# A gated FFN on TensorE: root of a tile one phase sooner, pairs to group 61, the last q in fp16 halves, idle bf16 products at the head

### What does this kernel compute?

```python
scale = cond @ norm_w.T + 1.0
ms = jnp.mean(x * x, axis=-1, keepdims=True)
h = x * (scale[:, None, :] * jax.lax.rsqrt(ms + EPS))
u = h @ up_w.T
val, gate = jnp.split(u, 2, axis=-1)
h = val * jax.nn.gelu(gate, approximate=False)
hq = h + jax.lax.stop_gradient(act_quant(h) - h)          # per token, to 127 steps of its largest
wq = down_w + jax.lax.stop_gradient(weight_quant(down_w) - down_w)   # to -1, 0, 1 times a mean
y = hq @ wq.T
return y + x
```

### What does the change do?

Four things. (1) ScalarE squares a tile's quarters one phase sooner, and GpSimd takes the root ahead of the low part of the sums and of `h_b`, instead of behind them. (2) Pairs go to group 61 (`W1` is 62), with the order of quantising and down products at the end fitted to it; the last two groups are plain. (3) The last group's q is written in fp16 in two halves of 512 columns, each transposed as soon as it is there, instead of int16, then a cast to bf16, then eight transposes. (4) Six fp32 transposes at the start become seven bf16 products of 512 columns on a constant tile that VectorE sets; four more of 256 columns stand between the first small products. What they write is never read.

```diff
--- before.py
+++ after.py
@@ -28,7 +28,7 @@
     XS, HS, QS, US, HA = 6, 3, 6, 3, 4
     DEQ = 16
 
-    W0, W1 = 12, 60
+    W0, W1 = 12, 62
     NP = (W1 - W0) // 2
     NPH = NJ * NP
     AS_HERE = (2, W1 - 2)
@@ -48,7 +48,7 @@
 
         if g < 8:
             return max(0, g - 2)
-        return min(G, g - 1 if g <= W1 else g)
+        return min(G, g - 1 if g < W1 else g)
 
     def downed(g):
 
@@ -93,10 +93,11 @@
             return ctx.enter_context(nc.semaphore(name))
 
         ident = sb("ident", [P, P], fp32)
-        ident_bf = sb("ident_bf", [P, P], bf16)
+        ident_16 = sb("ident_16", [P, P], fp16)
         ones = sb("ones", [P, P], fp32)
         half_neg = sb("half_neg", [P, NG], fp32)
         eps = sb("eps", [P, NG], fp32)
+        awake = sb("awake", [P, CW], bf16)
         table = sb("table", [P, 1], fp32)
         cn_sb = sb("cn_sb", [C, B + D], fp32)
         cond_sb, norm_sb = cn_sb[:, 0:B], cn_sb[:, B:B + D]
@@ -160,10 +161,9 @@
         trec = sb("trec", [P, 2], fp32)
         deq = sb("deq", [P, DEQ], fp32)
         q_grid = sb("q_grid", [P, 2, FF], fp16)
-        q_int = sb("q_int", [P, FF], int16)
-        q_bf = sb("q_bf", [P, FF], bf16)
+        q_last = sb("q_last", [P, FF], fp16)
         qT = sb("qT", [P, QS, NF, P], fp16)
-        qT_last = sb("qT_last", [P, NF, P], bf16)
+        qT_last = sb("qT_last", [P, NF, P], fp16)
         y_out = sb("y_out", [P, 2, NG, D], fp32)
 
         ps_gate = [pb(f"ps_gate{i}", [P, CW]) for i in range(US)]
@@ -173,6 +173,7 @@
         ps_grow = [ps_gate[0], ps_gate[1]]
         ps_cross = [ps_val[0], ps_val[1]]
         ps_first = [ps_gate[2], ps_val[2]]
+        u_last = unit(G - 1, NJ - 1)
         last_bank = {G - 3: ps_val[unit(G - 1, 0) % US], G - 2: ps_gate[unit(G - 1, 1) % US]}
 
         def y_bank(g):
...
...
@@ -505,9 +507,9 @@
             pool.wait_ge(const_ready, 4)
             nc.gpsimd.affine_select(out=ident[:, :], in_=ident[:, :], compare_op=ALU.not_equal, fill=1.0,
                                     base=0, pattern=[[-1, P]], channel_multiplier=1).then_inc(const_ready, 1)
-            nc.gpsimd.memset(tmax_last[:, :], QMIN).then_inc(identb_ready, 1)
+            nc.gpsimd.memset(tmax_last[:, :], QMIN).then_inc(ident16_ready, 1)
             pool.wait_ge(const_ready, 5)
-            nc.gpsimd.tensor_copy(ident_bf[:, :], ident[:, :]).then_inc(identb_ready, 1)
+            nc.gpsimd.tensor_copy(ident_16[:, :], ident[:, :]).then_inc(ident16_ready, 1)
             rms_of(0, 0, F32G)
             rms_of(0, F32G, NG)
             low_part(2)
@@ -541,10 +543,11 @@
                 else:
                     if i + 2 < NP:
                         own_low(i + 2)
+                    if g % NG == 3 and g // NG + 2 < NT:
+                        rms_of(g // NG + 2)
+                    if i + 2 < NP:
                         sums_low(i + 2)
                     h_b(p - 1)
-                    if g % NG == 3 and g // NG + 2 < NT:
-                        rms_of(g // NG + 2)
             h_b(NPH - 1)
             for g in range(W1, G - AHEAD):
                 low_part(g + AHEAD)
@@ -659,8 +662,8 @@
 
             def last_take():
                 act.wait_ge(last_turned[0], 1)
-                nc.scalar.copy(qT_last[:, 0:NF // NJ, :].rearrange("p f t -> p (f t)"),
-                               ps_gate[2][:, :].bitcast(bf16)[:, 0:CW]).then_inc(last_qT[0], 1)
+                nc.scalar.copy(qT_last[:, 0:NF // NJ, :].rearrange("p f t -> p (f t)").bitcast(int16),
+                               ps_gate[(u_last + 1) % US][:, :].bitcast(int16)[:, 0:CW]).then_inc(last_qT[0], 1)
 
             for n in range(F32G):
                 nc.scalar.dma_start(x_sb[:, 0, n, :], x_tiles[0, :, n * D:(n + 1) * D]).then_inc(x_first[n], 16)
@@ -741,7 +744,9 @@
                         sums_high(i + 2)
                     elif i + 2 == NP:
                         high_part(W1 + 1)
-                one_square(g // NG + 2, g % NG)
+                if p == 0:
+                    one_square(g // NG + 2, 0)
+                one_square((g + 1) // NG + 2, (g + 1) % NG)
             for g in range(W1, G + 1):
                 if W1 < g:
                     gelu(g - 1, 1)
@@ -952,10 +957,9 @@
 
                 g = G - 1
                 dve.wait_ge(trec_ready, g + 1)
-                nc.vector.tensor_scalar(q_int[:, :], act_h[:, g % HA, :, :].rearrange("p j c -> p (j c)"),
-                                        trec[:, g % 2:g % 2 + 1], 127.0, ALU.mult, ALU.mult).then_inc(qint_ready, 1)
-                dve.wait_ge(qint_ready, 1)
-                nc.vector.tensor_copy(q_bf[:, :], q_int[:, :]).then_inc(q_ready, 1)
+                for j in range(NJ):
+                    nc.vector.tensor_scalar(q_last[:, j * CW:(j + 1) * CW], act_h[:, g % HA, j, :], trec[:, g % 2:g % 2 + 1],
+                                            127.0 * GRID, ALU.mult, ALU.mult).then_inc(q_half, 1)
 
             def sum_y(g):
                 t, n = g // NG, g % NG
@@ -984,7 +988,7 @@
 
             def last_group():
                 g, i = G - 1, (G - 1) % 2
-                dve.wait_ge(identb_ready, 1)
+                dve.wait_ge(ident16_ready, 1)
                 dve.wait_ge(h_ready, unit(G - 1, 0) + 1)
                 nc.vector.tensor_reduce(tmax_last[:, 0:1], act_h[:, g % HA, 0, :], AX.X, ALU.max,
                                         apply_absolute_value=True).then_inc(last_max, 1)
@@ -998,8 +1002,8 @@
                 dequant_scale(g)
                 sum_y(g - 4)
                 dve.wait_ge(last_turned[1], 1)
-                nc.vector.tensor_copy(qT_last[:, NF // NJ:NF, :].rearrange("p f t -> p (f t)"),
-                                      ps_gate[0][:, :].bitcast(bf16)[:, 0:CW]).then_inc(last_qT[1], 1)
+                nc.vector.tensor_copy(qT_last[:, NF // NJ:NF, :].rearrange("p f t -> p (f t)").bitcast(int16),
+                                      ps_gate[(u_last + 2) % US][:, :].bitcast(int16)[:, 0:CW]).then_inc(last_qT[1], 1)
                 sum_y(g - 3)
                 sum_y(g - 2)
                 sum_y(g - 1)
@@ -1015,13 +1019,14 @@
                 nc.vector.reciprocal(drec[:, :], dmean[:, :]).then_inc(drec_ready, 1)
                 nc.vector.tensor_copy(dunit[:, 0:1], dmean[:, :])
                 nc.vector.tensor_scalar(dunit[:, 1:2], dmean[:, :], comp[:, 1, GATE:GATE + 1], None, ALU.mult)
-                chain(nc.vector.tensor_scalar(dunit[:, 2:3], dmean[:, :], 1.0 / 127.0, None, ALU.mult))
+                chain(nc.vector.tensor_scalar(dunit[:, 2:3], dmean[:, :], 1.0 / (127.0 * GRID), None, ALU.mult))
 
             def ternary_down_weights():
                 dve.wait_ge(dwint_ready, 1)
                 nc.vector.tensor_scalar(dw_q[:, :, :], dw_int[:, :, :], 1.0, -1.0, ALU.min, ALU.max)\
                     .then_inc(dw_ready, 1)
 
+            nc.vector.memset(awake[:, :], 1.0).then_inc(awake_ready, 1)
             dve.wait_ge(cond_loaded, 16)
             nc.vector.tensor_copy(cond_rep[:, :, :], cond_sb[:, 0:BT].unsqueeze(2).broadcast_to([C, BT, SP_B]))\
                 .then_inc(rep_ready, 1)
@@ -1107,22 +1112,25 @@
                     scale_h(g + AHEAD)
                 if g > W1:
                     combine(g - 1, 1)
+                sum_downed(g)
                 quantise_step(g)
-                sum_downed(g)
                 combine(g, 0)
             last_group()
 
         @block.tensor
         def _(pe):
-            def keep_awake(n):
+            def keep_awake(n, cols):
                 for _ in range(n):
-                    nc.tensor.transpose(ps_awake[:, 0:P], ident[:, :], ident[:, :])
+                    nc.tensor.matmul(ps_awake[:, 0:cols], awake[:, 0:P], awake[:, 0:cols], start=True, stop=True)
 
             def first_scale():
                 for k in range(KD):
                     ins = nc.tensor.matmul(ps_scaleT[:, k * BT:(k + 1) * BT], norm_sb[:, k * P:(k + 1) * P],
                                            cond_sb[:, 0:BT], start=True, stop=True)
+                    if k < KD - 1:
+                        keep_awake(1, CW // 2)
                 ins.then_inc(scaleT_summed, 1)
+                keep_awake(1, CW // 2)
 
             def turn_x(g):
                 pe.wait_ge(x_first[g], 16)
@@ -1270,14 +1278,14 @@
                     ins.then_inc(last_half, 1)
 
             def last_turn():
-                pe.wait_ge(identb_ready, 2)
+                pe.wait_ge(ident16_ready, 2)
                 pe.wait_ge(gelu_ready, unit(G - 1, NJ - 1) + 1)
-                pe.wait_ge(q_ready, G)
                 for j in range(NJ):
-                    bank = (ps_gate[2], ps_gate[0])[j][:, :].bitcast(bf16)
+                    pe.wait_ge(q_half, j + 1)
+                    bank = ps_gate[(u_last + 1 + j) % US][:, :].bitcast(fp16)
                     for f in range(NF // NJ):
                         c = j * CW + f * P
-                        ins = nc.tensor.transpose(bank[:, f * P:(f + 1) * P], q_bf[:, c:c + P], ident_bf[:, :])
```

(11 more changed lines are left out.)

### Where does the old version spend its time?

One profiled execution on the slowest core, in us unless ns is written; L12 is line 12 of the kernel. 1 busy time (PEld: TensorE's weight loads), 2 busy tenths in 40 slices (PEclk: granted clock), 3 DMA queues, 4 the chain that ended last, 5 costly groups with the idle time before them and its releaser, 6 DMA issues.

```text
span 381.3 us, 6502 instructions
## 1 busy us (share of the span) xinstructions
PE 373.3 (98%) x1928; PEld 190.9 (50%) x1928; DVE 317.8 (83%) x618; ACT 266.5 (70%) x484; POOL 198.2 (52%) x274
## 2 busy tenths in 40 slices
PE   7999999999999999999999999999999999999996
PEld 4444455555544555454455545454554545454555
DVE  3699799968889887888989788898879889878876
ACT  3556876658878787787778778777877877765221
POOL 2158712454576666657666665766666566633100
PEclk9999999999999999999999999999999999999999
DMA  7255466487964848496584968756494756553533
GB/s 254 100 165 113 110 112 139 116 203 95 199 134 117 162 95 195 96 206 127 129 146 100 193 99 213 120 131 158 88 191 98 160 117 141 104 105 80 111 93 129
DMA packets 127931, 51.91 MB, mean 136 GB/s; under 512 B 119512, under 2 KB 123416, under 8 KB 127896
## 3 DMA queue, kind: packets, MB, share of 16 engines
q1 hardware_dynamic: 127608, 51.24, 62.6%
q10 hardware_dynamic: 288, 0.26, 0.2%
HBM read 13.60 MB, written 8.52 MB: 58 GB/s over the span
## 4 chain that ended last, share of the span: by engine, by line
PE 91%; DVE 5%; DMA 1%; issue 1%; ACT 0%; DVEq 0%; SPq 0%; ACTq 0%
PE ps_y L1304 13%; PE ps_gate L1169 12%; PE ps_gate L1171 11%; PE ps_gate L1170 11%; PE ps_val L1171 6%; PE ps_val L1169 6%; PE ps_val L1170 6%; PE ps_gate L1157 3%; PE ps_gate L1162 3%; PE ps_gate L1160 3%; PE ps_val L1160 3%; PE ps_val L1162 3%; PE ps_val L1157 3%; PE ps_gate L1150 2%; PE ps_val L1150 2%; DVE val_b L904 2%
## 5 line engine op out<-in xcount | busy, mean ns | idle before, releaser
L922 DVE TENSOR_REDUCE tmax<-act_h 128x1 f32<-128x1024 f32 x63 | 76.3, 1212 | 0.9
L482 POOL TENSOR_TENSOR act_h<-val_b,gel 128x512 f32<-128x512 f32 x48 | 61.5, 1282 | 12.3 <-issue 7.1
L651 ACT ACTIVATE q_grid<-act_h,trec 128x1024 f16<-128x1024 f32 x56 | 63.8, 1138 | 2.4 <-DVE trec L931 2.4
L473 POOL TENSOR_TENSOR sums_hl<-sums,sums_hl 128x512 f16<-128x512 f32 x24 | 27.8, 1158 | 67.9 <-ACT sums_hl L609 67.9
L1304 PE MATMUL ps_y<-dw_q,qT 128*128 128x256 bf16 x488 | 62.7, 273 | 0.0
L1304 PEld LDWEIGHTS ps_y<-dw_q,qT 128*128 128x128 f16 x488 | 47.8, 98 | 17.7
L904 DVE TENSOR_TENSOR val_b<-ps_gate,cross 128x512 f32<-128x512 f32 x48 | 33.0, 688 | 20.8 <-PE ps_gate L1171 20.7
L867 DVE SCALAR_TENSOR_TENSOR own<-x_sb,rms_s,scale_tok 128x256 f32<-128x256 f32 x48 | 33.2, 731 | 5.8 <-POOL rms_s L444 5.8
L1169 PE MATMUL ps_gate<-wt_hi,sumsT 128*128 128x512 f16 x96 | 36.5, 380 | 0.3
L1170 PE MATMUL ps_gate<-wt_lo,sumsT 128*128 128x512 f16 x96 | 36.4, 379 | 0.0
L1171 PE MATMUL ps_gate<-wt_hi,sumsT 128*128 128x512 f16 x96 | 36.4, 379 | 0.0
(11 more groups left out here) (175 smaller groups left out, 841.8 us busy)
## 6 DMA issues: line engine op xcount, KB each, us to landing
x_sb<-x SPq DMA_DIRECT2D x15, 512.0 KB, 5.2
out<-y_out SPq DMA_DIRECT2D x15, 512.0 KB, 3.4
w_in<-up_wT SPq DMA_DIRECT2D x4, 512.0 KB, 6.9
scale_tok<-scale_dram SPq DMA_DIRECT2D x15, 128.0 KB
dw<-down_wT SPq DMA_DIRECT2D x1, 1024.0 KB, 5.9
qT<-q_grid SPq DMA_TRANSPOSE x63, 3.2
out<-y_out SPq DMA_DIRECT2D x4, 128.0 KB, 2.0
ownT<-own_hl SPq DMA_TRANSPOSE x24, 2.8
```

Source lines behind the costliest of these rows:

```text
L482: nc.gpsimd.tensor_tensor(act_h[:, g % HA, j, :], val_b[:, p % 2, :], gel[:, 2 + p % 2, :], ALU.mult)\
L651: nc.scalar.activation(q_grid[:, g % 2, :], act_h[:, g % HA, :, :].rearrange("p j c -> p (j c)"), ACT.Copy, scale=trec[:, g % 2:g % 2 + 1] ...
L922: nc.vector.tensor_reduce(tmax[:, i:i + 1], act_h[:, g % HA, :, :], AX.XY, ALU.max, apply_absolute_value=True).then_inc(tmax_ready, 1)
```

### What were the times without the change?

| | before |
|---|---|
| median of 3 runs | 383.58 us (383.44 to 383.81) |
| the profiled execution's own time | 383.08 us |
| its span | 381.3 us |
| TensorE (PE) busy | 373.3 us, 98% |
| VectorE (DVE) busy | 317.8 us, 83% |
| ScalarE (ACT) busy | 266.5 us, 70% |
| GpSimd (POOL) busy | 198.2 us, 52% |
| granted TensorE clock | 1.00 over the whole span |

### Did it help?

Change in run time: -2.5%.

| | before | after |
|---|---|---|
| median, same chip | 383.69 us (383.44 to 384.18, 4 runs) | 374.02 us (373.89 to 374.15, 4 runs) |
| ratio, 95% interval | | 0.9746 (0.973 to 0.9763) |
| the profiled execution's own time | 383.08 us | 374.07 us |
| its span | 381.3 us | 372.3 us |
| TensorE idle in the span | 8.0 us | 5.2 us |

The kernel is 9.7 us faster.

A forecast was written before the change was run, and what follows sets the result against it. The prediction took TensorE to bound almost everything, busy 373 of 381.3 us. Middle 5.5, head 1.6 and tail 1.0 summed to 8.1 us off, so 375.5 us, range 373.8 to 378.3.

The forecast's parts named there:

- the largest term: Middle: eleven losses of TensorE at new tiles go when the root comes sooner, counted as 5.5 us.
- Step 1: Middle, each new tile: VectorE waits 0.58 us for `rms_s` before `own`, so TensorE loses 0.53 us, 11 times.
- Step 2: Middle: a square one phase sooner lets the root fit GpSimd's idle hole, removing all 11 losses: 5.8 us, or 5.5.
- Step 3: Head: if idle products have TensorE at full speed when weights land, 1.9 us go from early fp32 products; taken as 1.6.
- Step 4: Tail: extra pair saves 1.3 us, fp16 halves about 0.55, VectorE about 0.8 late at last group; net 1.0 us.
- The strongest rival: Extra square and doubled quantising delay ScalarE and VectorE every tile, head stays half-speed, tail loses 2 us: 385 us; slower 0.03.

### Why was the prediction right, and which of its steps was not?

The measured 374.02 us lies inside the range of 373.8 to 378.3 us, near its fast end and 1.5 us under the 375.5 us that was forecast, and the three terms all had the right sign. But the largest term rested on half of its mechanism.

**The main cause.** Two thirds of the gain, 6.2 of the 9.0 us between the two profiled spans, come from the paired stage, from VectorE being late in the first phase of eleven tiles. There VectorE has to form the scaled rows `own` of the tile's first pair (in the eleventh tile plain rows `h`), for which it needs GpSimd's root of the mean squares, and TensorE then needs what VectorE forms next, `val_b`. In the kernel before, the root came 0.58 us late, and GpSimd's next work, the product `h_b`, ran beside `own`, which then took 1.87 us instead of 0.88. Together VectorE was 1.57 us late, and 0.54 us of it reached TensorE. With the sooner squares and the new order on GpSimd alone, the kernel took 376.98 us where the one before took 383.53, and ten phases went from 5.95 to 5.41 us.

**Step 1, "VectorE stands 0.58 us before `own`, and therefore TensorE loses 0.53 us": the loss is right in size, its cause is incomplete.** The row that gave the 0.58 us of idle time also said that the two `own` operations took 1.87 us, and the prediction did not ask why. With nothing beside them they take 0.88 us. In the kernel before, `h_b` stood right behind the root, started at 108.22 us, and so ran beside `own`, which started at 108.30 us. Two runs tell the halves apart. With `h_b` held back until `own` was written, and the wait of 0.58 us left as it was, the kernel took 377.60 us: 5.9 us came without any sooner root. With the root ahead of the other work on GpSimd but the squares left late, the wait was gone and the kernel took 385.93 us, 2.4 us slower than before, because two `h_b` then stood beside `own` and it took 2.73 us. To take away the slow work is enough for the gain. To take away the wait while the slow work grows is a loss.

That the wait alone goes, with `own` left at 1.87 us, was not tried. The four cases below give an estimate. VectorE's lateness is the wait plus what `own` takes beyond 0.88 us. At 1.57 us and at 1.85 us of it, the product of TensorE that waits for `val_b` started 0.35 and 0.54 us behind its place (and another 0.2 us went a little later at a copy of ScalarE's); at 0.57 and 0.23 us it was in its place. So about 1.2 to 1.3 us of lateness (1.57 - 0.35 and 1.85 - 0.54) cost nothing. The 0.99 us of slow work alone would be less than that, so by this estimate to take away the wait alone would have been enough as well: it takes both parts to reach TensorE, and the prediction saw one.

The four cases, from one timeline each at a tile's first pair:

| kernel | wait before `own` | `h_b` beside `own` | two `own` | late in all | phase | time |
|---|---|---|---|---|---|---|
| before | 0.58 us | 1.19 us | 1.87 us | 1.57 us | 5.95 us | 383.5 us |
| root first, squares late | 0 | 2.44 us | 2.73 us | 1.85 us | 6.14 us | 385.9 us |
| `h_b` held back | 0.57 us | 0 | 0.88 us | 0.57 us | 5.41 us | 377.6 us |
| root first and squares sooner | 0 | 0.43 us | 1.11 us | 0.23 us | 5.41 us | 377.0 us |

`own` is a VectorE operation with two fp32 tensors in SBUF, `h_b` a GpSimd operation that reads two from there. The Trainium skill, page "SBUF — State Buffer", section "Who interferes with whom", says that such a VectorE instruction contends with a GpSimd one that reads SBUF, and that whichever issues first has the shared ports for the whole instruction while the other blocks. The traces agree: the longer `h_b` stands beside `own`, the longer `own` takes, and with the root first and the squares late it ends 0.3 us behind the second `h_b`. In the kernel before, `own` ended 0.68 us after the recorded end of `h_b` where 0.88 us of it should still have been due, so either something of it ran beside `h_b`, or the recorded end is late; GpSimd's spans are rough.

**Why the squares are needed.** With the squares late, GpSimd stands for 3.94 us, until 105.16 us, waiting for them with the root at the head of its queue, and the low part of the sums and both `h_b` come after it, onto `own`. The squares alone change nothing (383.46 us against 383.53), since the root's place behind another `h_b` and the sums holds it. Each half of the edit alone is worth nothing or less, and both together 6.6 us.

**Step 2, "all eleven losses go, 5.8 us, or 5.5 with something kept back": too low.** Ten phases gave 0.54 us each, the eleventh with the one behind it 0.50, and a twelfth, which the prediction did not have, 0.27: 6.2 us, and nothing was kept back. What the twelfth lost, the traces do not show.

**Step 3, the head, 1.6 us: right in size where it comes.** In the profiled execution after, the first four fp32 products took 1.98 us instead of 3.77 and started 0.15 us later, and the paired stage began 1.64 us sooner. The prediction made the term hang on an "if": that the idle products have TensorE at full speed by the time the weights land. That holds in some executions only, as far as their times tell. With the idle products of the start alone (seven in front, four between the first small products), six executions of ten took 381.2 to 381.7 us and four 383.9 to 384.2, that is 0.4 to 0.7 us slower than the 383.5 us of the kernel before; with the seven in front alone, three of ten took 381.3 to 381.6. One execution of each was profiled: one of 381.20 us with all the idle products, which had the four fp32 products at 1.93 us, and one of 384.58 us with the seven alone, which had them at 3.78 us, up to 11 us of the timeline, where the next four took 1.98. That is half speed against full speed, though the profile gives a granted clock of 1.00 throughout. The Trainium skill, page "TensorE: Matmul & The Clock Gate", section "Part 1: The HAM clock gate", says that the time of the rise varies from run to run, as it depends on where the start of the kernel falls. That agrees with the two clusters, but no run here shows that it is the cause. All four timed executions of the changed kernel lay within 0.3 us, so none of them shows the slower case. If it comes as often there as with the idle products alone, that was luck, about one chance in eight (0.6 to the fourth); an execution in the slower case would take some 2.5 us more, about 376.5 us, an estimate from the distance of the two clusters, and would still be in the range.

**Step 4, the tail, 1.0 us net: right in each mechanism, sizes off by a few tenths.** The extra pair gave 1.29 us (forecast 1.3). The fp16 halves gave 0.63 us (0.55). The two groups quantised in one step made VectorE 0.60 us late for the last group (0.8). Net 1.3 us, read from the two traces alone; neither part was run by itself.

**Where the 1.5 us lie.** The middle gave 0.7 us more than the 5.5 that were forecast, the tail 0.3. Some 0.6 us are no step of the prediction: the medians differ by 9.7 us and the two profiled spans by 9.0.

**One reading did not hold, and no term rests on it.** The prediction began with nearly all of TensorE's idle time ending at four releasers. The four waits of TensorE in the profile before sum to 4.7 of its 8.0 us; 3.0 more lie behind its last product.

**The strongest rival, 385 us**, had the extra square and the doubled quantising load ScalarE and VectorE in every tile. There is no square more: both profiles have 64, 26.3 us. ScalarE's busy time rose from 266.5 to 272.6 us with the extra pair, VectorE's fell from 317.8 to 312.8, and no phase became longer.

### What carries over to other kernels?

Where an operation waits, look also at how long it takes against its like: in the pairs without the wait `own` took 1.10 us for two, and 0.88 with nothing beside it, so 1.87 was a larger delay than the 0.58 us of idle time in front of it, and it pointed at the other engine. Before moving an operation ahead in an engine's queue, make sure that its input is there by then, or it holds up all that stands behind it and drops that work onto a worse place. Where a VectorE operation with two SBUF operands lies on the path, keep GpSimd's large elementwise work off its time: here one wait on GpSimd was worth 5.9 of the 6.6 us that the earlier root gave.

### What was not expected of the hardware?

- VectorE's operation on two SBUF tensors of 128x256 went from 0.88 us for two to 1.87 us beside one GpSimd product of 128x512, and to 2.73 us beside two.
- With the same program and idle products ahead of the first real ones, the executions fell into clusters at 381.2 to 381.7 and 383.9 to 384.2 us. In the profiled ones of two such programs the first four fp32 products took 1.93 us (381.20 us in all) and 3.78 us (384.58 us in all).
- The granted clock in the profile read 1.00 in stretches in which the products took twice their time (the first four fp32 products 3.77 us before, the later fours 1.9), so here the start had to be judged by durations.
